# Scattering every block's result back from a long ring, and the first half of the graph layer with two banks

## What was changed

In layer 4 every block's result is now scattered, through a ring of 30 results (6 in `mid`, 16 in `FB`, 8 in `fs`), and the stores and gathers of the first half are gone. The groups of the first half are loaded with plain DMAs during the steps of the second half, and their sums are made there; those of the second half come at the end, where ScalarE multiplies the second result by its weight. GpSimd issues the second half's slot scatters in one piece. The last group of layer 3 is placed in fewer steps. In layer 1 the neighbour product has two banks in turn and stands ahead of the next group's turn and of the hidden product, and the loop products of the output come before the neighbour products and, for the first tile, before the last second product.

```diff
-    OFF_LAST = dict(stats=0, nb=1, apply=1, t1=2, scaled=3, graph=4, resid=5, statsd=5, nbd=7, applyd=7,
-                    t2=8, logit=9, lg=10)
+    OFF_LAST = dict(stats=0, nb=1, apply=1, t1=2, scaled=2, graph=3, resid=4, statsd=4, nbd=5, applyd=5,
+                    t2=6, logit=6, lg=7)
...
-    EARLY = 4
-    FINAL = {AT[("D", 0, D0[1] + 7 + 8 * (g + 1))]: g for g in range(EARLY)}
-    LAST = [8, 9, 4, 10, 11, 12, 13, 5, 14, 15, 6, 7]
-    ORDER = list(range(EARLY)) + LAST
+    FINAL = {AT[("D", 0, D0[1] + 18 + 2 * n)]: g for n, g in enumerate(range(*PD[0]))}
+    LAST = list(range(*PD[1]))
...
+        def neigh_bank(b):
+            return bank[1] if b % 2 == 0 else bank[6]
...
+        LY = LZ + 16 + 8
+
+        def results_d(j):
+
+            k = j % LY
+            if k < LZ:
+                return ybD[:, k, :, :]
+            k -= LZ
+            rest, k = (FB_flat[:, QT * RW:], k) if k < 16 else (fs_flat, k - 16)
+            return rest[:, k * BT * D:(k + 1) * BT * D].rearrange("p (t d) -> p t d", t=BT)
...
             def load_z(g):
-                n = g - PD[1][0]
+
+                p = part_of(g, PD)
+                n = g - PD[p][0]
                 if n == 0:
-                    for k in range(LZ):
-                        sp.wait_ge(z_out[k], 16 * BT * (held(k, LZ, ND) - held(k, LZ, D0[1])))
-                if n >= 4:
-                    sp.wait_ge(z_in[n % 4], 16 * (n // 4))
-                sp.dma_start(zl[n].rearrange("p (c w) -> p c w", c=NT),
+                    for k in range(ZS):
+                        sp.wait_ge(z_out[k], 16 * BT * held(k, ZS, D0[p + 1]))
+                    if p == 0:
+
+                        sp.wait_ge(d_scat[1], scat_total(1, PD))
+                if p == 0 and n >= 4:
+                    sp.wait_ge(x_done, n - 3)
+                if g >= 4:
+                    sp.wait_ge(z_in[g % 4], 16 * (g // 4))
+                sp.dma_start((zg[g % 4] if p == 0 else zl[n]).rearrange("p (c w) -> p c w", c=NT),
                              ZD[2 * N * g:2 * N * (g + 1), :].rearrange("(c p j) d -> p c (j d)", p=P, j=2)
-                             ).then_inc(z_in[n % 4], 16)
+                             ).then_inc(z_in[g % 4], 16)

...
-                    if 3 <= i < D0[1] + 3:
-                        store_d(i - 3)
+                if k + 2 in FINAL and FINAL[k + 2] < 4:
+                    load_z(FINAL[k + 2])
                 if k - 1 in FINAL:
                     store_x(FINAL[k - 1])
-            store_x(EARLY - 1)
+                    if FINAL[k - 1] + 4 < PD[0][1]:
+                        load_z(FINAL[k - 1] + 4)
...
-            def scatter_z(j):
-
-                pool.wait_ge(e_y, j + 1)
-                for t in range(BT):
-                    pool.indirect_dma_start(ZD[:, :],
-                                            bass.IndirectOffsetOnAxis(ap=idx[:, j % 12, t:t + 1], axis=0),
-                                            ybD[:, j % LZ, t, :], None).then_inc(z_out[j % LZ], 16)
-
-            def gather_z():
-
-                for k in range(LZ):
-                    pool.wait_ge(y_out[k], 16 * stored_d(k, D0[1]))
-
-                pool.wait_ge(g_used, PB[-1][1])
-                pool.wait_ge(c_gp, G)
-                for g in range(*PD[0]):
-                    if g >= 4:
-                        pool.wait_ge(x_done, ORDER.index(g - 4) + 1)
-                    z = zg[g % 4].rearrange("p (c j d) -> p c j d", c=NT, j=2)
-                    for c in range(NT):
-                        for j in range(2):
-                            pool.indirect_dma_start(z[:, c, j, :], None, YD[:, :],
-                                                    bass.IndirectOffsetOnAxis(ap=slotD[:, j, g * NT + c:g * NT + c + 1], axis=0)
-                                                    ).then_inc(z_gath[g % 4], 16)
-                            yield
+            def scatter_z():
+
+                for j in range(ND):
+                    pool.wait_ge(e_y, j + 1)
+                    pool.wait_ge(e_ix, j + 1)
+                    if j >= ZS:
+                        pool.wait_ge(z_out[j % ZS], 16 * BT * (j // ZS))
+                    for t in range(BT):
+                        pool.indirect_dma_start(ZD[:, :],
+                                                bass.IndirectOffsetOnAxis(ap=idx[:, j, t:t + 1], axis=0),
+                                                results_d(j)[:, t, :], None).then_inc(z_out[j % ZS], 16)
+                    yield

...
+                if kind == "D" and i >= 2 and k <= max(RANKS_D) + 1:
+                    some_of(back, 1)
...
-                    rate = max(rate, 4)
-                if kind == "D" and i >= D0[1] + 3:
-                    scatter_z(i - 3)
-                    if i >= D0[1] + 5:
-                        some_of(back, 1)
+                    rate = 4 if q == 0 else 2 * MTD
                 some_of(more, rate if kind != "A" and k - 1 >= min(RANKS_D) else 0)
                 if kind == "D" and i in D0:
                     some_of(more, 10 ** 6)
-            scatter_z(ND - 2)
-            scatter_z(ND - 1)
-            some_of(back, 10 ** 6)
+            some_of(back, ND)

...
                 def neigh(b):
-                    if done + b > 0:
-                        pe.wait_ge(a_uT, done + b)
+                    if done + b > 1:
+                        pe.wait_ge(a_uT, done + b - 1)
                     for m in range(NT):
-                        ins = mm(bank[1][:, :], f[:, b, m * D:(m + 1) * D], adjT_sb[:, m, :],
+                        ins = mm(neigh_bank(b)[:, :], f[:, b, m * D:(m + 1) * D], adjT_sb[:, m, :],
                                  start=(m == 0), stop=(m == NT - 1))
                     ins.then_inc(a_up, 1)
...
                     turn(0)
+                    neigh(0)
+                    turn(1)
                     if q == 0:
                         pe.wait_ge(wA_in, W_FIRST_A)
-                    neigh(0)
                 elif i == 1:
-                    turn(1)
+                    neigh(1)
                     hidden(0)
-                    neigh(1)
+                    turn(2)
                 elif i == 2:
-                    turn(2)
+                    neigh(2)
                     hidden(1)
                     second(0)
-                    neigh(2)
+                    turn(3)
                 elif i == 3:
-                    turn(3)
+                    neigh(3)
                     hidden(2)
                     second(1)
-                    neigh(3)
                 else:
+                    hidden(3)
                     second(2)
-                    hidden(3)
+
+                    graph_loop(q, 0, range(QB - 1))
                     second(3)
+                    graph_loop(q, 0, range(QB - 1, QB))
+
+            def graph_loop(q, c, bs):
+
+                z = bank[4 + c % 2]
+                if 0 in bs:
+                    pe.wait_ge(a_zfree, q * NT + (c + 1))
+                pe.wait_ge(a_h, q * QB + bs[-1] + 1)
+                for b in bs:
+                    mm(z[:, b * D:(b + 1) * D], h1A[:, b, c * P:(c + 1) * P], wA[:, 2, :],
+                       start=(b == 0), stop=False, skip_group_check=True)

             def graph_second(q, c):
+                if c >= 1:
+                    graph_loop(q, c, range(QB))
                 pe.wait_ge(a_g, QB * (q + 1))
-                pe.wait_ge(a_zfree, q * NT + (c + 1))
                 z = bank[4 + c % 2]
                 for m in range(NT):
-                    mm(z[:, :], adjT_sb[:, m, c * P:(c + 1) * P], gA[:, m, :, :], start=(m == 0), stop=(m == NT - 1))
-                for b in range(QB):
-                    ins = mm(z[:, b * D:(b + 1) * D], h1A[:, b, c * P:(c + 1) * P], wA[:, 2, :],
-                             start=False, stop=True, skip_group_check=True)
+                    ins = mm(z[:, :], adjT_sb[:, m, c * P:(c + 1) * P], gA[:, m, :, :], start=False, stop=(m == NT - 1),
+                             skip_group_check=True)
                 ins.then_inc(a_z, 1)

...
+            def weigh(g):
+
+                n = g - PD[1][0]
+                if n == 0:
+                    act.wait_ge(d_wt, 2)
+                act.wait_ge(z_in[g % 4], 16 * (g // 4 + 1))
+                z = zl[n].rearrange("p (c j d) -> p c j d", c=NT, j=2)[:, :, 1, :]
+                for c in range(NT):
+                    ins = act.activation(z[:, c, :], z[:, c, :], ACT.Copy, scale=wD[:, 1, g * NT + c:g * NT + c + 1])
+                ins.then_inc(z_w, 1)
...
             def d_result(j):
                 dve.wait_ge(e_yp, j + 1)
-                n, k = j - LZ, j % LZ
-                if 0 <= n < D0[1]:
-                    dve.wait_ge(y_out[k], 16 * stored_d(k, n + 1))
-                elif n >= D0[1]:
-                    dve.wait_ge(z_out[k], 16 * BT * (held(k, LZ, n + 1) - held(k, LZ, D0[1])))
-                dve.tensor_tensor(ybD[:, j % LZ, :, :],
+                n = j - LY
+                if n >= 0:
```

(105 more changed lines are left out.)

## The program it belongs to

```python
# 1 graph layer (adj is 512 x 512)
h = relu(f @ w1_loop + adj @ (f @ w1_neigh) + b1)
h = relu(h @ w2_loop + adj @ (h @ w2_neigh) + b2);      x = x + (f + h) * 0.5
# 2 routed layer: 6 experts, 2 for each row
x = x + sum over the row's 2 experts of weight * expert(f)
# 3 graph layer with scaled copies of f: concat(f, f*s1, ...) @ W + b
# 4 routed layer: 8 experts, 2 for each row, hidden size 512
h = gelu((xn * ln_g[e] + ln_b[e]) @ W1[e] + b1[e]);  y = h @ W2[e] + b2[e]
x = x + sum over the row's 2 experts of weight * y
```

## Where the time went without the edit

| | before |
|---|---|
| time, median of 3 runs | 966.12 us |
| the profiled execution: its own time, and its span | 967.54 us, 965.7 us |
| granted TensorE clock, mean | 0.952 |
| TensorE matmul busy | 863.5 us (89%) |
| VectorE busy | 535.9 us (55%) |
| ScalarE busy | 423.5 us (44%) |
| GpSimd busy | 426.0 us (44%) |
| bytes moved by DMA | 90.76 MB, mean 94 GB/s |
| chain that ended last | TensorE 76%, VectorE 9%, GpSimd 6%, issue 4% |
| TensorE busy from 0 to 250, 250 to 608, 608 to 889, 889 to 966 us | 217.1, 335.6, 273.6, 23.3 us |

### Its profile

How to read it: one execution, slowest core, us unless ns; L and a number is a source line. 1 busy time by engine, 2 the same in 40 slices (tenths; PEclk the granted TensorE clock), 3 DMA queues, 4 the chain that set the end, 5 groups by cost and what they waited for, 6 DMA issues and landing times.

```text
span 965.7 us, 15904 instructions
## 1 busy us (share of the span) xinstructions
PE 863.5 (89%) x4920; PEld 660.6 (68%) x4920; DVE 535.9 (55%) x1824; ACT 423.5 (44%) x958; POOL 426.0 (44%) x484
## 2 busy tenths in 40 slices
PE   8999999989898888999979999997999999999700
PEld 3454555545576676787756778896999899999700
DVE  4753481623635557887778676547433344454255
ACT  3305125162476555646545564542544444444300
POOL 3212047574001744530006774101777067777775
PEclk9999899999899999999989999998999999999955
DMA  8999001121134526100001112221443422332284
GB/s 251 247 216 277 1 0 53 38 85 34 49 94 136 157 69 236 39 23 1 1 1 42 53 53 81 55 57 46 128 122 103 106 83 81 108 95 80 62 277 119
DMA packets 118756, 90.76 MB, mean 94 GB/s; under 512 B 11546, under 2 KB 109600, under 8 KB 118420
## 3 DMA queue, kind: packets, MB, share of 16 engines
q1 hardware_dynamic: 105940, 63.50, 25.3%
q0 software_dynamic: 12736, 26.24, 8.6%
HBM read 41.18 MB, written 48.53 MB: 93 GB/s over the span
## 4 chain that ended last, share of the span: by engine, by line
PE 76%; DVE 9%; POOL 6%; issue 4%; ACT 2%; DMA 1%; DVEq 1%; POOLq 0%; ACTq 0%
PE bank L998 12%; PE bank L986 12%; PE bank L938 7%; PE bank L782 6%; PE bank L729 5%; PE bank L877 4%; PE bank L884 4%; PE bank L892 4%; POOL zd_rows L615 2%; POOL fs L632 2%; PE bank L798 2%; PE bank L738 2%; PE bank L803 2%; POOL ygx L632 2%; PE bank L849 2%
## 5 line engine op out<-in xcount | busy, mean ns | idle before, releaser
L1282 ACT ACTIVATE mid<-bank,mid 128x256 f32<-128x256 f32 x312 | 130.4, 470 | 169.4 <-PE bank L986 167.6
L606 POOL DMA_INDIRECT xd_slots<-FB,slotD x96 | 94.8, 987 | 149.7 <-DVEq L1683 121.1
L998 PE MATMUL bank<-early,mid 128*128 x1248 | 153.7, 277 | 3.6 <-DVE mid L1718 3.1
L998 PEld LDWEIGHTS bank<-early,mid 128*128 128x128 f32 x1248 | 147.3, 194 | 4.2 <-issue 4.1
L986 PE MATMUL bank<-mid 128*128 128x256 f32 x624 | 149.4, 383 | 0.2 <-ACT mid L1282 0.2
L986 PEld LDWEIGHTS bank<-mid 128*128 128x128 f32 x624 | 113.5, 192 | 13.0 <-issue 0.4
L596 POOL DMA_INDIRECT ygx<-yb_slots,slotB x64 | 61.7, 963 | 129.1 <-DMA yb_slots<-early 90.6
L615 POOL DMA_INDIRECT zd_rows<-mid,idx x78 | 76.4, 980 | 48.6 <-DVE mid L1718 27.0
L1718 DVE TENSOR_TENSOR mid<-bank,early 128x256 f32<-128x256 f32 x78 | 33.1, 424 | 82.3 <-PE bank L998 80.3
L1703 DVE TENSOR_SCALAR mid<-bank,lngb_sb 128x256 f32<-128x256 f32 x78 | 42.4, 543 | 57.4 <-PE bank L976 57.2
L581 POOL DMA_INDIRECT xb_slots<-FB,slotB x64 | 61.7, 963 | 26.2 <-issue 19.1
(11 more groups left out here) (219 smaller groups left out, 1450.6 us busy)
## 6 DMA issues: line engine op xcount, KB each, us to landing
xd_slots<-FB SPq DMA_DIRECT2D x12, 845.0 KB, 14.1
mid<-xd_slots SPq DMA_DIRECT2D x78, 130.0 KB, 2.4
xb_slots<-zeros SPq DMA_DIRECT2D x2, 2688.0 KB, 18.6
early<-xb_slots SPq DMA_DIRECT2D x42, 128.0 KB, 2.4
yb_slots<-early SPq DMA_DIRECT2D x42, 128.0 KB, 1.8
yd_slots<-mid SPq DMA_DIRECT2D x39, 128.0 KB, 1.9
out<-xs SPq DMA_DIRECT2D x16, 256.0 KB, 2.6
early<-zd_rows SPq DMA_DIRECT2D x8, 512.0 KB, 6.3
```

Of the source, the lines that this page charges most:

```text
L606: pool.indirect_dma_start(XD[:, :], bass.IndirectOffsetOnAxis(ap=slotD[:, j, t:t + 1], axis=0), ftile(1, t // NT, t % NT), None).then_inc( ...
L998: ins = mm(outer[j % 2][:, t * D:(t + 1) * D], hT[:, j % 2, k, t * P:(t + 1) * P], W2b[:, bass.ds(e, 1), k * D:(k + 1) * D].rearrange("p a ...
L1282: act.activation(hT[:, j % 2, c, :], bank[1 + c // 2][:, (c % 2) * BLK:(c % 2 + 1) * BLK], ACT.Gelu, bias=W1s[:, j % LW, H + c:H + c + 1]) ...
```

## On the chip

Run time went down by 2.6%.

The changed kernel took 943.07 us (median of 4 runs, 940.14 to 944.12) against 966.84 us for the kernel before (4 runs, 965.99 to 971.45): a ratio of 0.9743, 95% interval 0.9709 to 0.9778. The kernel is faster by some 24 us. The profiled execution took 940.14 us, its span is 938.4 us.

The account below looks back on a forecast made before the run. TensorE paces the last expert layer's blocks, but GpSimd's queue of indirect DMAs sets the end. 966 us less 18 at the end and 4 in the graph layer gives 944 us, range 935 to 956.

Parts of the forecast that it names:

- 18 us at the end: After the last scatter: eight groups make 18 us, the last store 4; the end at about 948 us, 18 us less than before.
- 4 us in the graph layer: Graph layer: the second bank and the new order take away TensorE's 3.1 us wait and about 1 us of other gaps.
- 29 gathers stood between the last scatter and the last sum: End of the kernel before: 29 first-half gathers fill GpSimd's time from the last scatter at 920.35 us to 957.05.
- eight sums for the new tail: End of the last expert layer: eight groups at 2.3 us each make 18 us.
- One group was taken as 2.3 us: Tail: each group takes 2.3 us, the length of one sum and the estimate of one load.
- the last store as 4 us: End of the kernel: the last store takes 4 us after the eight groups.
- the added scatters would fall into idle time: GpSimd in the last expert layer: most of 78 added scatters fall in idle time, 33.10 us of it in one piece.
- the second half's slot scatters would start 9 us earlier: GpSimd in the last expert layer: the 64 slot scatters start at about 661 us instead of 670.08.
- run 81 us in one piece: GpSimd in the last expert layer: the 64 slot scatters take 81 us without a break, to 742 us.
- the last scatter would come where it came before: GpSimd in the last expert layer: the scatters end at about 918 us, with hiccups 920; before, the last was at 920.35.
- The strongest way to the other side: First-half loads make VectorE wait and TensorE stall some 5 us in each of eight: 984 us; slower by over 1% got 0.03.
- 3.1 us of waits ahead of the second product: Graph layer: TensorE waits 3.1 us ahead of the second product; the second bank and the order take that away.

## Looking back

### Why the prediction was right

The prediction was 944 us, from 18 us at the end and 4 us in the graph layer; 943.07 us was measured. Its range held and so did the direction. Two of its terms were somewhat small, and one reason was given too simply.

**The main cause.** Some three quarters of the gain are at the end. The time behind the last block's result fell from 53.2 to 33.0 us, because the first half's results no longer come back at the end. That is 20.2 of the 27.3 us between the two profiled executions. With the graph layer put back as it was and the rest of the change kept, the ratio was 0.979, 2.1% of the whole 2.6%. The prediction had put 18 us there.

**The reason for the tail.** The prediction named one: 29 gathers stood between the last scatter and the last sum. That was half of it. The kernel before with 32 of the gathers left out and nothing else changed took 959.2 us beside 968.9, and its tail was 42.3 us instead of 53.2: 10.9 us, of which 3.9 are the last scatter's lag behind the last block (4.0 us instead of 7.9), since fewer gathers stood between the scatters. Then VectorE was the limit, with twelve sums of 2.44 us in a row behind the first load. With the four sums of the first half put ahead of them, the time was 953.2 us and the tail 34.9: another 7.4 us. The changed kernel made all eight sums of the first half while the blocks ran, and let ScalarE weigh the second results, which shortened eight sums from 19.6 to 16.2 us in the traces; against that, its last scatter lags by 7.5 us and not by 4.1. Its tail is 33.0, the last 1.9 us of the 20.2. The prediction counted eight sums for the new tail and so had the right size, but never said that four had left it. A reader who had taken the gathers away and kept the order of the sums would have had half of the tail's gain.

**The tail's terms.** One group was taken as 2.3 us, the length of a sum and an estimate of a load, and the last store as 4 us. Measured were 2.03 us a group (919.27 to 935.48 us for eight) and 2.9 us from the last sum to the end (935.48 to 938.4). These two terms were some 3 us too long together, and that is most of why the tail gave 20.2 us and not 18. VectorE set the pace of the groups, not the loads: with VectorE alone in the sums it was 2.44. From the last scatter to the first sum were 6.4 us, predicted 6.2.

**The scatter queue.** The prediction said that the added scatters would fall into idle time, that the second half's slot scatters would start 9 us earlier and run 81 us in one piece with nine blocks scattered ahead, and that the last scatter would come where it came before. Measured against the first hidden product of layer 4, they started 6.4 us earlier (63.1 us after it instead of 69.5), ran 81.6 us, had nine blocks (18 scatters) ahead, and the last scatter started 7.5 us after the last result, before 7.9. The queue ran without a pause over 0.31 us from the first slot scatter, 202 indirect DMAs in 258 us. When the slot scatters ended, 32 results were made and 9 scattered, a lag of 23 blocks in a ring of 30; predicted were 22. That its queue set the end with TensorE close behind it was shown by leaving out 16 of them, 20 us of work: in the traces the last scatter came 2.7 us after the last result instead of 7.5, and the tail was 28.3 us instead of 33.0. The kernel took 938.0 us; the timed runs (ratio 0.9715 against 0.9743, intervals that overlap) do not settle the size. How much the faster placing of the last group of layer 3 gave was not tried alone.

**TensorE's blocks were not disturbed.** The strongest way to the other side was that the loads and sums of the first half would stall the blocks, for 984 us. The eight sums stand between blocks at steps of 7.47 us (828.40, 835.88, 843.34 and so on, 2.3 us each), and from the first hidden product to the last result layer 4 took 312.5 us after and 311.8 before. None of TensorE's waits there is put down to a sum or to a load of the first half.

**The graph layer.** Predicted were 4 us, from 3.1 us of waits ahead of the second product and 1 us of other gaps. The traces show more: layer 2's first block turned 8.3 us earlier, and so it did with the graph layer's change alone. The four traces with the new order have that turn at 239.5 to 240.2 us, the four with the old one at 247.4 to 248.8. The wait ahead of the second product fell by 2.7 us, but that ahead of the hidden product fell by 3.6, a term that the prediction took as 1 us; new waits of 2.5 us came ahead of the router's first product and of the turns. In sum TensorE's idle time in this stretch fell by 4.7 us (14.3 to 9.6), near the forecast, and its busy time by 4.0 us (217.4 to 213.4), which the prediction did not have. A part of that is the granted clock: the neighbour products of the first output tile took 3.70 us instead of 6.54 in the third round of four groups, and 5.40 instead of 3.70 in the fourth, 1.1 us less together. This is hardly the chance of one execution: the third round's took 3.70 us in all four traces with the new order, and 6.4 to 6.7 us in three of the four with the old one. Why the rest of the busy time fell was not tested; the hidden product's is 0.9 us shorter. Of the 8.3 us the timed runs show about 5 (ratio 0.9948 with the graph layer's change alone, interval 0.9923 to 0.9973). In that kernel's trace 2.5 us went in the dense part of layer 2, where the same code took 239.0 us with a lower clock and 236.5 with a higher one. Whether an earlier start makes that likelier, or it was chance, stays open. So the forecast of 4 us came close to the timed gain partly by luck: it did not have the busy time, and the timed runs showed only a part of what the traces gained in layer 1.

### What to carry to other kernels

Count what stands behind the last product on every engine, not only on the one that the chain of waits names: with GpSimd's gathers gone, VectorE's twelve sums held the end, and 7 of the tail's 20 us came from moving four of them. Work that can be finished in a stage where its engine has idle time should leave the tail even where it looks free there. A queue that has run without a gap since long before the end is the next limit; here one that was 20 us shorter gave 4.7 us of the tail in the traces, and then TensorE's blocks set the end.

### What the runs showed of the hardware

An indirect DMA of 128 rows of 512 bytes took GpSimd 0.94 to 1.19 us, mostly 0.96, and 0.30 us of issue, in gathers and in scatters, beside loads and with none; the last scatter landed 2.25 us after its start, and the medians of the groups are 2.2 to 2.9 us. 202 in a row, 64 of them with rows of 520 bytes, kept a pace of 1.28 us. The Trainium skill, DMA: Bandwidth & Descriptors, section "Anatomy of one DMA — SWDGE (gpsimd) path", has a fixed part of 2.0 us and the bytes at 436 GB/s, which gives 2.15 us for 64 KB as an estimate; the trace agrees (2.25 us).

The eight loads of 512 KB at the end overlapped well enough that VectorE waited for the first only (3.86 us in the chain), and ScalarE for one more, 0.67 us.

The granted clock of the same stretch of code differed between two kernels whose TensorE program is the same up to it. In the dense part of layer 2 the changed kernel had 1.00, the level of 2.4 GHz, from 358.35 to 363.00 us, and the kernel with the graph layer's change alone 0.53 from 358.67 to 364.90, nearly all of it at the level of 1.2 GHz. In the 10 us before, TensorE had been busy for 7.37 us in the one and for 7.43 in the other. The cost was 2.6 us. In the graph layer the eight neighbour products of the third round took 6.54 us at 0.56 before and 3.70 us at 1.00 after, behind 10 us in which TensorE had been busy for 9.55 and 9.06 us. A gain of 8 us in an early stage came out as about 5 in the time. So a difference of 2 or 3 us between two profiled executions is not to be put down to the code without the rows in between.
